# Two DMA queues for the fold quarters and the x tiles, and transposes tile by tile

## The edit

The Wo parts of all quarters come from SyncE's queue, the Wv parts from ScalarE's (the last in two column halves, each with a semaphore of its own). SyncE loads x tiles 0 and 2, ScalarE x tiles 1 and 3, these and the last Wv part behind its first copy. The transposes go tile by tile, each waiting only for its own tile, into the same four banks; all four stand between the third and the fourth f32 product, where before the first bank stood there and the other three behind the fourth product. ScalarE copies the banks before it splits Wqk, VectorE takes the banks before the low part of the first up weights and the sum of Wk, and `sum_wk` moves from beside `gate(0)` to beside `up(0)`.

```diff
--- before.py
+++ after.py
@@ -64,7 +64,7 @@
 put("own", [0], (1, UP))
 put("split_x", range(KD, KD + 2), (1, DOWN))
 put("split_x", range(2 * KD, 3 * KD), (3, GATE), (3, UP))
-put("sum_wk", [0], (0, GATE))
+put("sum_wk", [0], (0, UP))
 put("centre_wk", [0], (0, DOWN))
 put("store_fold", range(KD), (0, DOWN), (1, GATE))
 put("guess", [1], (4, UP))
@@ -194,9 +194,11 @@
         B_GATE, B_UP, B_SIDE, B_AX = 4, 5, 6, 4
         TURN_BANKS = (B_GATE, B_SIDE, B_SIDE + 1, B_UP)
 
-        wvo_loaded = [sem(f"wvo_loaded{j}") for j in range(KD)]
+        wo_loaded = [sem(f"wo_loaded{j}") for j in range(KD)]
+        wv_loaded = [sem(f"wv_loaded{j}") for j in range(KD - 1)]
         x_loaded = [sem(f"x_loaded{t}") for t in range(TT + BLOCKS - 1)]
-        wv_first_loaded, wqk_loaded = sem("wv_first_loaded"), sem("wqk_loaded")
+        wv_last_loaded = [sem(f"wv_last_loaded{i}") for i in range(2)]
+        wqk_loaded = sem("wqk_loaded")
         gu_loaded = [sem(f"gu_loaded{u}") for u in range(2)]
         down_loaded = [sem(f"down_loaded{u}") for u in range(2)]
         const_ready = sem("const_ready")
@@ -248,6 +250,9 @@
         HALVES = (slice(0, DIM // 2), slice(DIM // 2, DIM))
         OUT_PARTS = [(t, slice(0, DIM)) for t in range(TT - 1)] + [(TT - 1, half) for half in HALVES]
 
+        def load_own(eng, t):
+            eng.dma_start(xn_whole[:, t, :], x[t]).then_inc(x_loaded[t], 16)
+
         block = ctx.enter_context(nc.Block())
 
         @block.sync
@@ -261,19 +266,15 @@
                 wait(sp, down_done, c - 1)
                 sp.dma_start(down_whole[c % 2][:], wdown[c]).then_inc(down_loaded[c % 2], 16)
 
-            def load_wvo(j):
-                sp.dma_start(fold_whole[:, j], wvo[j]).then_inc(wvo_loaded[j], 16)
-
             def load_x(n):
                 sp.dma_start(xn_whole[:, tiles_of(n), :], x[tiles_of(n)].rearrange("t p d -> p t d")
                              ).then_inc(x_loaded[TT + n - 1], 16)
 
-            sp.dma_start(fold_whole[:, 0, WO], wvo[0, :, WO]).then_inc(wvo_loaded[0], 16)
-            for j in range(1, KD - 1):
-                load_wvo(j)
-            for t in range(TT):
-                sp.dma_start(xn_whole[:, t, :], x[t]).then_inc(x_loaded[t], 16)
-            load_wvo(KD - 1)
+            for j in range(KD - 1):
+                sp.dma_start(fold_whole[:, j, WO], wvo[j, :, WO]).then_inc(wo_loaded[j], 16)
+            for t in range(0, TT, 2):
+                load_own(sp, t)
+            sp.dma_start(fold_whole[:, KD - 1, WO], wvo[KD - 1, :, WO]).then_inc(wo_loaded[KD - 1], 16)
             load_gu(0)
             sp.dma_start(wqk_whole[:], wqk).then_inc(wqk_loaded, 16)
             load_down(0)
@@ -340,12 +341,12 @@
                     ins = mm(dst, stat(a), mov(b), start=(first and i == 0), stop=(last and i == 2))
                 return ins
 
-            def fold_whole_part(ks):
-
-                pe.wait_ge(wvo_loaded[KD - 1], 16)
-                for k in ks:
-                    mm(ps[:, k, :], fold_whole[:, KD - 1, WV, k * P:(k + 1) * P], fold_whole[:, KD - 1, WO, :],
-                       start=False, stop=True).then_inc(fold_done, 1)
+            def fold_whole_part(k):
+
+                pe.wait_ge(wo_loaded[KD - 1], 16)
+                pe.wait_ge(wv_last_loaded[k // 2], 16)
+                mm(ps[:, k, :], fold_whole[:, KD - 1, WV, k * P:(k + 1) * P], fold_whole[:, KD - 1, WO, :],
+                   start=False, stop=True).then_inc(fold_done, 1)
 
             def fold_part(j, i):
 
@@ -359,13 +360,14 @@
                     mm(ps[:, k, :], fold[a][:, j, WV, k * P:(k + 1) * P], fold[b][:, j, WO, :],
                        start=(j == 0 and i == 0), stop=False)
 
-            def turn(k):
-
-                pe.wait_ge(xn_ready, TT)
-                for t in range(TT):
-                    last = nc.tensor.transpose(ps[:, TURN_BANKS[k], t * P:(t + 1) * P],
-                                               xn_whole[:, t, k * P:(k + 1) * P], ident[:])
-                last.then_inc(xt_done, 1)
+            def turn(t):
+
+                pe.wait_ge(xn_ready, t + 1)
+                for k in range(KD):
+                    one = nc.tensor.transpose(ps[:, TURN_BANKS[k], t * P:(t + 1) * P],
+                                              xn_whole[:, t, k * P:(k + 1) * P], ident[:])
+                    if t == TT - 1:
+                        one.then_inc(xt_done, 1)
 
             def sum_wk(_):
 
@@ -460,11 +462,11 @@
             for j in range(KD - 1):
                 for i in range(3):
                     fold_part(j, i)
-            fold_whole_part(range(KD - 1))
-            turn(0)
-            fold_whole_part([KD - 1])
-            for k in range(1, KD):
-                turn(k)
+            for k in range(KD - 1):
+                fold_whole_part(k)
+            for t in range(TT):
+                turn(t)
+            fold_whole_part(KD - 1)
             gate(0)
             up(0)
             for c in range(1, HC):
@@ -598,21 +600,32 @@
                       "keys": make_keys, "keys_split": split_keys, "own": make_own, "scores": scores,
                       "exp": exponentials, "split_p": split_p, "split_xn": split_xn}
 
-            act.dma_start(fold_whole[:, 0, WV], wvo[0, :, WV]).then_inc(wv_first_loaded, 16)
+            def load_wv(j):
+                act.dma_start(fold_whole[:, j, WV], wvo[j, :, WV]).then_inc(wv_loaded[j], 16)
+
+            load_wv(0)
+            load_wv(1)
             act.wait_ge(const_ready, 2)
             nc.scalar.activation(std[:, 0:1], ones_square[:, 0:1], ACT.Sqrt, bias=eps_col[:, 0:1]).then_inc(std_ready, 1)
             act.wait_ge(std_ready, 1)
+            load_wv(2)
             for j in range(KD - 1):
-                act.wait_ge(wvo_loaded[j], 16)
+                act.wait_ge(wo_loaded[j], 16)
                 copy(fold_hi[:, j, WO], fold_whole[:, j, WO]).then_inc(wo_hi_ready, 1)
+                if j == 0:
+                    for t in range(1, TT, 2):
+                        load_own(act, t)
+                    for i, half in enumerate(HALVES):
+                        act.dma_start(fold_whole[:, KD - 1, WV, half], wvo[KD - 1, :, WV, half]
+                                      ).then_inc(wv_last_loaded[i], 16)
             act.wait_ge(aggr_ready, TT)
             nc.scalar.activation(std[:], mv[:, 0:TT, 1], ACT.Sqrt, bias=eps_col[:, 0:1]).then_inc(std_ready, 1)
             split_gu(0, GATE)
             split_gu(0, UP)
+            for k in range(KD):
+                turn(k)
             act.wait_ge(wqk_loaded, 16)
             copy(wqk_hi[:], wqk_whole[:]).then_inc(wqk_hi_ready, 1)
-            for k in range(KD):
-                turn(k)
             act.wait_ge(wqk_hi_ready, 1)
             nc.scalar.activation(std[:, 0:1], ones_square[:, 0:1], ACT.Silu)
             split_gu(1, GATE)
@@ -833,10 +846,7 @@
                     rest(fold_lo[:, j, w], fold_whole[:, j, w], fold_hi[:, j, w]).then_inc(wvo_lo, 1)
 
             for j in range(KD - 1):
-                if j == 0:
-                    dve.wait_ge(wv_first_loaded, 16)
-                else:
-                    dve.wait_ge(wvo_loaded[j], 16)
+                dve.wait_ge(wv_loaded[j], 16)
                 nc.vector.tensor_copy(fold_hi[:, j, WV], fold_whole[:, j, WV]).then_inc(wv_hi_ready, 1)
                 fold_rests(j)
             statistics(0)
```

## What the kernel has to compute

```python
x = L0_attn_hidden_states                    # [2, 2048, 512], float32
xn = (x - mean(x)) / sqrt(var(x) + 1e-5)      # layer norm over the last axis

# attention: 16 heads share one score matrix of rank 64
q, k = xn @ Wq.T, xn @ Wk.T                   # Wq, Wk: [64, 512]
scores = 16 heads, each q @ k.T               # [2048, 2048] of a batch
s = (softmax(scores) @ (xn @ Wv.T)) @ Wo.T    # Wv, Wo: [512, 512]

# feed-forward, hidden 2048
f = (silu(xn @ w_gate.T) * (xn @ w_up.T)) @ w_down.T
out = x + s * silu(f)
```

## The kernel as it stood

| | |
|---|---|
| three runs | 248.94, 228.92, 249.33 us (median 248.94) |
| profiled execution | 229.43 us, span 227.7 us |
| spans of the 8 cores | 224.9 to 227.7 us, granted clock 0.990 to 1.000 |
| TensorE busy | 220.2 us (97% of the span) |
| VectorE, ScalarE busy | 159.0 us (70%), 113.9 us (50%) |
| DMA | 26.68 MB, mean 117 GB/s |
| chain that ended last | TensorE 95%, DMA 3% (the first quarter), VectorE 1% |

### Profiler output for the unedited kernel

The page is one execution under the profiler, slowest core; times in us unless marked ns, Lnnn a source line. Parts: engine busy times, 40 slices in busy tenths (PEclk is TensorE's granted clock), DMA queues, the critical chain, the costliest instruction groups (busy, mean ns, idle before and its releaser), DMA issues.

```text
span 227.7 us, 3379 instructions; the slowest of 8 cores (224.9 to 227.7 us)
## 1 busy us (share of the span) xinstructions
PE 220.2 (97%) x978; PEld 181.7 (80%) x978; DVE 159.0 (70%) x294; ACT 113.9 (50%) x198; POOL 4.3 (2%) x20
## 2 busy tenths in 40 slices
PE   6599999999999999999999999999999999999994
PEld 6486788888888888888888888888888888888883
DVE  0588795998965967678988573999420899962254
ACT  2214986566453666664345279655116999302200
POOL 1000000000006000000000000000000000000000
PEclk9799999999999999999999999999999999999998
DMA  5999958594213030404303412421202700000013
GB/s 88 278 328 313 378 162 348 153 351 144 73 67 138 3 138 1 138 3 140 135 21 121 140 50 90 141 101 42 46 0 89 282 0 1 0 3 0 0 46 138
DMA packets 9617, 26.68 MB, mean 117 GB/s; under 512 B 896, under 2 KB 1152, under 8 KB 8960
## 3 DMA queue, kind: packets, MB, share of 16 engines
q1 hardware_dynamic: 9312, 25.17, 32.9%
q10 hardware_dynamic: 288, 1.31, 2.0%
HBM read 24.38 MB, written 2.10 MB: 116 GB/s over the span
## 4 chain that ended last, share of the span: by engine, by line
PE 95%; DMA 3%; DVE 1%; issue 0%; DVEq 0%
PE ps L340 64%; PE ps L478 19%; PE ps L359 4%; PE ps L404 3%; DMA fold_whole<-wvo 3%; PE ps L385 2%; PE ps L347 2%; PE ps L366 1%; DVE g L894 0%; DVE fold_hi L840 0%; DVE x_res L897 0%; PE ps L373 0%; DVEq L896 0%; DVEq L893 0%; DVEq L837 0%
## 5 line engine op out<-in xcount | busy, mean ns | idle before, releaser
L340 PE MATMUL ps<-xt_own,gu_hi 128*128 128x512 f32 x256 | 79.1, 390 | 0.1
L340 PEld LDWEIGHTS ps<-xt_own,gu_hi 128*128 128x128 f32 x256 | 47.8, 188 | 10.2 <-issue 0.5
L340 PE MATMUL ps<-xt_own,gu_lo 128*128 128x512 f32 x128 | 49.8, 389 | 0.0
L659 DVE TENSOR_TENSOR gu_lo<-gu_whole,gu_hi 128x512 fp32r<-128x512 f32 x32 | 21.7, 684 | 10.5 <-ACT gu_hi L525 10.5
L340 PEld LDWEIGHTS ps<-xt_own,gu_lo 128*128 128x128 f32 x128 | 24.0, 188 | 5.0
L340 PE MATMUL ps<-down_hi,gated_hi 128*128 128x512 f32 x64 | 24.9, 389 | 0.0
L340 PE MATMUL ps<-down_lo,gated_hi 128*128 128x512 f32 x64 | 24.9, 389 | 0.0
L340 PE MATMUL ps<-down_hi,gated_lo 128*128 128x512 f32 x64 | 24.9, 389 | 0.0
L478 PE MATMUL ps<-p_hi,xn_hi 128*128 128x512 f32 x64 | 24.9, 389 | 0.0
L478 PE MATMUL ps<-p_lo,xn_hi 128*128 128x512 f32 x64 | 24.9, 389 | 0.0
L478 PE MATMUL ps<-p_hi,xn_lo 128*128 128x512 f32 x64 | 24.9, 389 | 0.0
(11 more groups left out here) (112 smaller groups left out, 321.5 us busy)
## 6 DMA issues: line engine op xcount, KB each, us to landing
gu_whole<-wgu SPq DMA_DIRECT2D x16, 512.0 KB, 3.7
down_whole<-wdown SPq DMA_DIRECT2D x16, 256.0 KB, 2.7
xn_whole<-x SPq DMA_DIRECT2D x3, 1024.0 KB, 8.4
xr_whole<-xt SPq DMA_DIRECT2D x2, 1024.0 KB, 17.7
fold_whole<-wvo SPq DMA_DIRECT2D x3, 512.0 KB, 9.0
xn_whole<-x SPq DMA_DIRECT2D x4, 256.0 KB, 9.2
fold_scratch<-fold_out SPq DMA_DIRECT2D x1, 1024.0 KB, 6.9
xr_whole<-xt ACTq DMA_DIRECT2D x1, 1024.0 KB, 6.5
```

The costliest lines, as they stand in the source:

```text
L340: ins = mm(dst, stat(a), mov(b), start=(first and i == 0), stop=(last and i == 2))
L659: return nc.vector.tensor_tensor(dst, whole, first.bitcast(F32), ALU.subtract)
```

## On the chip

The kernel now needs 1.8% more time.

The changed kernel is slower by 1.8%: the ratio to the kernel before is 1.0184, with a 95% interval of 1.0132 to 1.0235. Its runs are 233.45, 233.78 and 234.07 us beside 228.80 and 228.92 us of before. Both kernels also have executions (253.92 us after, 248.94 and 249.33 us before) in which the cores of one die are granted a lower clock; the ratio leaves them out, and so does all that follows.

A forecast was written before the change was run, and what follows sets the result against it. TensorE was taken to bound the kernel, busy in 220.2 of 227.7 us. Plus 0.3 for the new order and 0.4 given back summed to zero within 0.3 us: 228.6 us beside 228.92 before, range 226.9 to 230.3 us.

The forecast's parts named there:

- The later quarters come with slack, so the moved loads cost nothing on the path: Before the first gate product: TensorE came to the second quarter only at 12.44 us, without a wait; earlier landing buys almost nothing.
- The way to slower: ScalarE's x tiles and last quarter's halves land late, hold statistics and transposes 5 us or more: 234 us; over 2% slower 0.05.
- The new order of work sums to zero within 0.3 us: Up to the first gate product: transposes ahead of the last f32 product cost 0.3 us, old holes give back 0.4.
- 0.3 had been added: First gate product: bank copies by ScalarE and VectorE end near 23.3 us, against 22.98 us now: plus 0.3.
- the holes between the first chunks: Second and third chunks started 1.00 and 0.77 us after the one before, where 0.68 would do: gives back 0.4.
- The first quarter might land sooner and save clock: From 8.00 to 12.50 us the clock is 0.62 of full; full speed there would be worth about 1.7 us.

## Review

### Why the prediction was wrong

The measured cause in one sentence: the last quarter's Wv part and, less so, the third quarter's Wv part and the x tiles landed late on ScalarE's DMA queue, beside loads on SyncE's queue that had time, so that on five of the eight cores, the slowest among them, TensorE stood still for 2 to 3 us in front of the last quarter's f32 products and then ran them wholly or in part at 1.2 GHz. The first product of the feed-forward (the first gate product), behind which both kernels take the same time, came at 26.40 us in the mean of the cores, for 21.33 us before. With all loads put back on their old queues and the new order of work kept, the kernel took 229.06 us, 0.9992 of the kernel before. With the last Wv part alone moved back to SyncE's queue, the loss fell from 1.84% to 0.58%.

Point by point:

- **The later quarters come with slack, so the moved loads cost nothing on the path.** This step failed. The sum of the forecast (228.6 us, 226.9 to 230.3 us) held no term for a moved load that lands later, and the kernel took 233.5 to 234.1 us. The slack was read from one core, the slowest, on which TensorE had started last; on five others it already waited 0.23 to 1.01 us for the last quarter. And it was read from a kernel in which nearly everything ahead of the first gate product came down one queue in the order of need; with that order gone, the slack was gone. The DMA was already nearly full in that kernel (share 0.94 from 8.00 to 18.00 us, 312 to 315 GB/s), as its row from 12.50 us on shows:

```profile
12.50:18.00 5.50, 5.50 (x26) 4.57 (x25) 4.56 (x15) 0.71 (x2) 0.00 (x0) 1.00 0.94 312
```

So the change could do little more than decide who is served first. It let SyncE's queue reach the gate weights, Wqk, down weights and two 1 MB loads while ScalarE's queue still held data for the next products: 1.26 MB of 3.92 MB went to ScalarE's queue between 5 and 18.3 us on the profiled core.
- **The way to slower was named and priced, but given too little chance.** The prediction said that ScalarE's loads might land late behind other traffic and cost 5 us or more, 234 us in all, and gave slower by over 2% a chance of 0.05. Loads on ScalarE's queue did land late behind other traffic. But it expected the statistics and the transposes to be held, and it was first the products of the third and the last quarter that waited for weights; and it put the whole 5 us down to waiting, where a part was the clock. So its 234 us agrees with the 233.5 to 234.1 us measured in size and not in its parts, which is partly luck. The time left the forecast's range, while the ratio of 1.0184 stays within 2%.
- **The cost of a wait was taken as the wait.** A part of the loss isn't waiting. Where the clock fell furthest, on the slowest core, it took 23.66 - 18.41 = 5.25 us from the first f32 product to the transposes, for 20.45 - 17.88 = 2.57 us on the slowest core of before, and the granted clock there was 0.50. In the mean of the eight cores it is less. Beside the kernel with only the order of work changed, the f32 products began 3.7 us later (19.26 us for 15.56 us) and the way from there to the transposes was 1.25 us longer (3.86 us for 2.61 us). On two cores the clock had fallen earlier: the third quarter's products took 4.4 and 4.6 us there at a granted clock of 0.61 and 0.63, for 3.0 us at 1.00 on a third core after a wait as long (2.50 us). An estimate from these numbers and from the six passes (2.81 us at full clock) is that the clock made up some 1.5 of the 5.1 us by which the first gate product came later. An experiment shows that it counts. With the last quarter alone made late on all cores the kernel took 2.0% longer than before, and with ten idle matmuls in that wait 1.2% longer, 1.8 us less in the mean of the runs, although the data came no sooner (the products that wait for it started at 18.3 us in the mean both times). The Trainium skill ("TensorE: Matmul & The Clock Gate", section "What's actually happening") says that the clock is the full one only as long as recent activity holds it there, and half otherwise. The traces agree: with the last quarter alone late, seven cores that stood 2.82 to 3.74 us took 4.23 to 4.51 us for six passes that take 2.81 us after a wait of 1.68 us.
- **The new order of work sums to zero within 0.3 us.** The sum was right, its parts were not. With only the order of work changed the first gate product came at 21.39 us in the mean of the cores, for 21.33 us before, and the time was 0.9992 of before [0.9967, 1.0017]. But on the slowest core, which waits for nothing in either kernel from the first f32 product to the transposes, the way from that product to the first gate product took 5.79 us for 5.10 us: 0.7 us more, where 0.3 had been added. Of the holes between the first chunks, 1.00 and 0.77 us, one became 0.91 us and the other stayed at 0.78 us, with 0.2 us more from the next two: 0.3 us came back in all, for 0.4 forecast. What made up for the rest was in no term: on six of the eight cores the old kernel's waits of 0.3 to 0.7 us ahead of the transposes are gone. To that extent the zero was luck.
- **The first quarter might land sooner and save clock.** It did not land sooner on the whole: the first products started at 5.1 to 7.1 us, 6.25 us in the mean of the cores, for 5.2 to 8.1 us and 6.29 us before.

Is ScalarE's queue itself slow? No: with SyncE's later loads held until the last Wv part was in, the products that wait for the last Wv part started at 15.6 to 16.5 us, where they had started at 18.2 to 20.2 us, and the ratio was 1.0119 for 1.0184. That this was not the whole way back goes with the other part of the cause: the x tiles and the third quarter's Wv part stand in the same queue and were late as well (waits of 0.36 to 0.89 us ahead of the transposes on six cores, of 0.73 to 2.79 us ahead of the third quarter on four).

The Trainium skill ("DMA: Bandwidth & Descriptors", section "Issuing engines are not separate DMA queues") states that transfers of all issuing engines run on the same 16 DMA engines and interleave, so that issuing from more of them saves only issue time. The traces agree: with the two queues 4.42 MB had come by 18.3 us in the mean of the cores, which is no more than the 4.61 MB of before. The total fell by 4%; what cost the time was the order in which it came.

What stays open: how much of the loss is owed to the last Wv part's being cut in two column halves. With the same halves on SyncE's queue no core waited for them; the whole part on ScalarE's queue was not tried.

### What to carry to other kernels

When the DMA engines are full, one queue in the order of need is a priority list, and a second queue breaks it: the first one runs on into loads that have time, and takes bandwidth from loads that have none. Before dealing loads to two queues, count for each deadline what both queues will have issued by then, not only what stands ahead in its own. Price a TensorE wait of some microseconds with the work after it at half clock as well; with the last quarter alone late, idle matmuls gave back 1.8 of the 4.6 us lost (2.01% of 229 us). It does not follow every wait: after one of 2.50 us in the changed kernel the granted clock was still 1.00. And read slack from all cores, not from the slowest alone.

### What the runs showed of the hardware that was not expected

- Two busy queues came to share by packets, not by bytes. From 13 to 16 us the two queues of the changed kernel had almost the same number of packets served on every core, within 6%, and from 16 to 18.3 us within 8% on seven of the eight. The bytes differ: on the profiled core 242 and 238 packets were 0.47 and 0.33 MB, then 180 and 151 packets were 0.53 and 0.14 MB, 2.9 and 0.9 KB a packet; the last Wv part's column halves are rows of 1 KB. The Trainium skill ("DMA: Bandwidth & Descriptors", section "Queues, rings and completion order") says that each DMA engine takes turns between its queues, a packet of several descriptors at a time. These counts agree with such turns if a turn holds as many of the profile's packets for either queue, which no run shows. Earlier the counts are not alike: from 9 to 13 us SyncE's queue had 1.5 to 2.8 times as many packets as ScalarE's on seven cores (287 and 267 on the profiled one), and from 5 to 9 us 491 for 163 on the profiled core, where ScalarE was still issuing until 7.3 us. Why the share was not even from 9 us on is open, and no run changed the size of a row.
- Matmuls whose results are thrown away made a kernel faster: 1.8 us in the mean for ten of them (2.3 us of TensorE time) in a wait of 2.8 to 3.7 us. In the changed kernel itself, where the waits differ from core to core, the slowest core did not have that wait; there the same ten cost their full time, and the kernel was no faster (ratio 1.0196 for 1.0184).
